# A symmetric product kept in PSUM between its sum and its multiplication, with the row sums on ScalarE

**Profile.** The page is one execution under the profiler, slowest core; times in us unless marked ns, Lnnn a source line. Parts: engine busy times, 40 slices in busy tenths (PEclk is TensorE's granted clock), DMA queues, the critical chain, the costliest instruction groups (busy, mean ns, idle before and its releaser), DMA issues.

```text
span 645.8 us, 15557 instructions
## 1 busy us (share of the span) xinstructions
PE 513.0 (79%) x5702; PEld 267.2 (41%) x5702; DVE 503.7 (78%) x1096; ACT 177.7 (28%) x331; POOL 382.5 (59%) x296
## 2 busy tenths in 40 slices
PE   5899899749498794968769695988949786797983
PEld 4454355334253442524435352534425343443441
DVE  4999679979967995959969699679969699693122
ACT  4433333123132221322223221322212231233432
POOL 0795167656956477645876469663876468664100
PEclk9755899958889696997969788897969879797998
DMA  8898789667938496666957869485956769330101
GB/s 268 299 360 258 256 296 325 229 222 276 318 125 287 156 316 230 214 214 223 296 202 253 266 218 296 167 291 163 334 201 214 251 240 328 140 103 2 33 1 34
DMA packets 104985, 143.75 MB, mean 223 GB/s; under 512 B 39376, under 2 KB 39376, under 8 KB 104912
## 3 DMA queue, kind: packets, MB, share of 16 engines
q1 hardware_dynamic: 88208, 138.56, 63.3%
q10 hardware_dynamic: 16704, 4.20, 2.9%
HBM read 138.54 MB, written 4.19 MB: 221 GB/s over the span
## 4 chain that ended last, share of the span: by engine, by line
DVE 41%; PE 29%; issue 19%; POOL 5%; ACT 2%; DMA 2%; DVEq 1%; POOLq 0%; SPq 0%; ACTq 0%
DVE s_store L674 20%; DVE s_store L661 14%; PE y L1046 11%; POOL colacc L609 5%; PE turned L1038 4%; PE y L1054 4%; PE mirror L976 4%; PE turned L990 2%; DVE x_scaled L704 1%; DMA w_ring<-in_adj_dram 1%; ACT back L855 1%; DVE d_half L698 1%; DVE squares L727 1%; DVE sums L721 1%; PE turned L942 1%
## 5 line engine op out<-in xcount | busy, mean ns | idle before, releaser
L609 POOL TENSOR_TENSOR colacc<-colacc,s_store 128x512 f32<-128x512 f32 (+3 forms) x221 | 280.6, 1270 | 82.6 <-DVE s_store L674 66.0
L674 DVE SCALAR_TENSOR_TENSOR s_store<-s_store,a_store 128x512 f32<-128x512 f32 (+1 forms) x320 | 272.6, 887 | 1.1 <-ACT a_store L824 0.5
L661 DVE TENSOR_TENSOR s_store<-mirror,w_ring 128x512 f32<-128x512 f32 (+1 forms) x320 | 179.2, 600 | 76.4 <-PE y L1054 62.1
L1046 PE MATMUL y<-s_store,x_scaled 128*64 128x512 f32 (+3 forms) x640 | 221.8, 590 | 1.6 <-DVE x_scaled L704 1.5
L855 ACT ACTIVATE back<-turned 128x512 f32<-128x512 f32 x240 | 131.8, 595 | 259.5 <-PE turned L1038 256.8
L1054 PE MATMUL y<-back,x_scaled 128*64 128x512 f32 (+3 forms) x576 | 199.6, 564 | 0.0
L976 PE MATMUL mirror<-ident,w_ring 64*128 64x64 f32 x2176 | 117.1, 246 | 40.4 <-DVE s_store L661 21.0
L976 PEld LDWEIGHTS mirror<-ident,w_ring 64*128 64x128 f32 x2176 | 95.4, 154 | 117.1 <-issue 76.5
L1038 PE MATMUL turned<-ident,s_store 64*128 64x64 f32 x1920 | 93.3, 241 | 50.1 <-ACT back L855 48.6
L1038 PEld LDWEIGHTS turned<-ident,s_store 64*128 64x128 f32 x1920 | 77.9, 152 | 93.6 <-issue 59.1
L600 POOL TENSOR_TENSOR colacc<-s_store 128x512 f32<-128x512 f32 (+1 forms) x32 | 36.5, 1139 | 124.9 <-DVE s_store L674 122.7
(11 more groups left out here) (70 smaller groups left out, 205.2 us busy)
## 6 DMA issues: line engine op xcount, KB each, us to landing
w_ring<-in_adj_dram SPq DMA_DIRECT2D x256, 512.0 KB, 6.5
x_in<-in_x_dram SPq DMA_DIRECT2D x8, 512.0 KB, 6.2
out_dram<-res ACTq DMA_DIRECT2D x7, 512.0 KB, 11.9
out_dram<-w_ring ACTq DMA_DIRECT2D x4, 128.0 KB, 2.1
res<-in_L_gnn_U_dram SPq DMA_DIRECT2D x1, 128.0 KB, 3.9
w_col<-in_L_gnn_w_scale_dram ACTq DMA_DIRECT2D x1, 0.5 KB, 3.3
```

What stands on the lines that cost most here:

```text
L609: pool.tensor_tensor(acc, acc, chunk, ALU.add).then_inc(cols_added, 1)
L661: dve.tensor_tensor(row_halves(s_store[:, at:at + width]), mirrored_chunk(parity, c), row_halves(w_blocks(m, k, col0 // P, KB)), ALU.add). ...
L674: dve.scalar_tensor_tensor(out=chunk, in0=chunk, scalar=1.0, in1=a_store[:, a0:a0 + width], op0=ALU.mult, op1=ALU.mult, accum_out=row_sums ...
L1046: pe.matmul(y[lane(J), J % 2, P * block0:SB], x_scaled[:, KB * I + k, :], s_store[:, at:at + SB - P * block0], start=first[J] == ("natural ...
```

**Timings so far.**

| what | value |
|---|---|
| time, median of 3 runs | 647.29 us (646.63 to 718.77) |
| the profiled execution | 647.62 us, its span 645.8 us |
| TensorE, busy in matmuls | 513.0 us, 79% of the span |
| VectorE | 503.7 us, 78% |
| GpSimd | 382.5 us, 59% |
| ScalarE | 177.7 us, 28% |
| chain that ended last | VectorE 41% (L674 20%, L661 14%), TensorE 29%, issue 19%, GpSimd 5% |
| VectorE L661 waited for TensorE's products L1054 | 62.1 us, 11 times |
| TensorE's turns L1038 waited for ScalarE's copies L855 | 48.6 us, 18 times |
| TensorE's turns L976 waited for VectorE's L661 | 21.0 us, 30 times |
| reciprocal of the degrees (L693), first and last of 8 | at 73.2 and 586.9 us, so 73.4 us a step |
| mean granted clock of TensorE | 0.850 |

**Computes.**

```python
B, N, C, R = 8, 2048, 64, 16            # adj: (8, 2048, 2048), x: (8, 2048, 64), U: (2048, 16)
Ws  = 0.5 * (adj + swapaxes(adj, -1, -2))
A   = sigmoid(U @ U.T)                  # the same for all 8 batches
K   = Ws * A[None]
deg = maximum(K.sum(axis=-1), 1e-12)
d   = rsqrt(deg)
K   = K * d[:, :, None] * d[:, None, :]
x   = layernorm(x + w_scale * einsum('bnm,bmc->bnc', K, x))      # over the 64 channels, eps 1e-5
```

**Change tried.** The sum is written back to the PSUM bank where the transposed block lies. The product with A reads it there and writes S to `s_store` as a plain `tensor_tensor`, without row sums. ScalarE reads each finished chunk of S with a `Copy` that accumulates its rows into `row_sums`, and throws the copied bytes away (`summed_row`). A bank pair of `mirror` is therefore free for the next turn after the product, no longer after the sum, and the wait for the old contents of `s_store` moves from the sum to the product. In the first step ScalarE's row sums follow its sigmoids with a lag of 6 chunks; in the others they stand behind its copies of each turn `t`, for chunks that are two turns `m` back. VectorE's sum over the four partial row sums is placed one turn later. In `ORDERS` some turns `m` are moved by one or two places.

```diff
+ROWS_LAG = 6
...
     "middle": """
-        m1 y0 m2 t0 t1 g0 g1 m3 t2 m4 g2 g3 t3 m5 g4 g5 m6 t4 g6 g7 m7 t5 g8 g9 t6 m8 g10 g11 m9 t7 g12 g13 m10
-        t8 g14 m11 g15 t9 g16 g17 t10 m12 g18 m13 g19 t11 m14 g20 g21 m15 t12 g22 m16 g23 m17 t13 g24 m18 g25
-        m19 t14 g26 a0 g27 t15 g28 g29 g30 s0 g31 s1""",
+        m1 y0 t0 m2 t1 g0 g1 m3 t2 g2 g3 m4 t3 g4 m5 g5 t4 m6 g6 g7 t5 m7 g8 g9 t6 g10 m8 g11 t7 m9 g12 g13 t8
+        m10 g14 g15 m11 t9 g16 g17 t10 g18 m12 m13 g19 t11 g20 m14 g21 m15 t12 g22 m16 g23 m17 t13 g24 g25 m18
+        m19 t14 g26 g27 a0 t15 g28 g29 g30 g31 s0 s1""",
...
+        summed_row = sbuf("summed_row", [P, SB // 2])[:, :].bitcast(mybir.dt.uint8)
...
             def add_mirror(b, parity, c):
...
+                chunk = mirrored_chunk(parity, c)
+                dve.tensor_tensor(chunk, chunk, row_halves(w_blocks(m, k, col0 // P, KB)), ALU.add).then_inc(summed, 1)
...
-                dve.tensor_tensor(row_halves(s_store[:, at:at + width]), mirrored_chunk(parity, c),
-                                  row_halves(w_blocks(m, k, col0 // P, KB)), ALU.add).then_inc(summed, 1)
...
-                chunk = s_store[:, at:at + width]
-                dve.scalar_tensor_tensor(out=chunk, in0=chunk, scalar=1.0, in1=a_store[:, a0:a0 + width], op0=ALU.mult, op1=ALU.mult,
-                                         accum_out=row_sums[:, KB * I + k, J:J + 1]).then_inc(s_ready, 1)
+                dve.tensor_tensor(row_halves(s_store[:, at:at + width]), mirrored_chunk(parity, c),
+                                  row_halves(a_store[:, a0:a0 + width]), ALU.mult).then_inc(s_ready, 1)
...
-                dve.wait_ge(s_ready, (p + 1) * NC)
+                dve.wait_ge(row_added_up, (p + 1) * NC)
...
-                        if m == 0 and has(b, 2):
+                        if m == 1 and has(b, 2):
                             sum_rows(p)
-                        if m == 1 and has(b, 2):
                             degrees(p)
...
+            def sum_row(b, parity, c):
+
+                _, I, J, k, _, width = CHUNKS[c]
+                if c == 0 and due(count := b):
+                    act.wait_ge(row_summed, count)
+                if due(count := b * NC + c - 1):
+                    act.wait_ge(row_added_up, count)
+                act.wait_ge(s_ready, b * NC + c + 1)
+                at = S_AT[parity, I, J, k]
+                act.activation(summed_row[:, SB * (c % 2):SB * (c % 2) + width], s_store[:, at:at + width], ACT.Copy,
+                               accum_out=row_sums[:, KB * I + k, J:J + 1]).then_inc(row_added_up, 1)
...
+                    if has(b, 0) and has(b, 1) and (kind == "t" or (kind, item) == ("s", 0)):
+                        turned_pairs = [m for what, m in order[:i] if what == "m"]
+                        ready = max(turned_pairs[-1] - MIRROR_PAIRS, 0) if turned_pairs else 0
+                        for c in range(2 * rows, NC if kind == "s" else 2 * ready):
+                            sum_row(b, parity, c)
+                        rows = max(rows, ready)
...
                 elif due(count := (b - step_before) * NC + 2 * n + 2):
-                    pe.wait_ge(summed, count)
+                    pe.wait_ge(s_ready, count)
```

More of the change, by code:

```diff
@@ L268 @@
     "second": """
-        t0 m0 m1 t1 g0 g1 t2 g2 g3 t3 g4 m2 m3 g5 t4 g6 g7 t5 g8 m4 m5 g9 t6 g10 g11 t7 g12 g13 m6 m7 t8 g14 g15
-        t9 g16 g17 t10 m8 m9 g18 g19 t11 g20 g21 t12 g22 m10 m11 g23 t13 g24 m12 g25 m13 t14 g26 m14 g27 m15 t15
-        g28 m16 g29 m17 g30 g31 m18 m19 a0 s0 s1""",
+        t0 m0 m1 t1 g0 g1 t2 g2 g3 t3 g4 m2 g5 m3 t4 g6 g7 t5 g8 m4 g9 m5 t6 g10 g11 t7 g12 g13 m6 t8 g14 m7 g15
+        t9 g16 g17 t10 m8 g18 m9 g19 t11 g20 g21 t12 m10 g22 g23 m11 t13 g24 m12 g25 m13 t14 g26 g27 m14 m15 t15
+        g28 g29 m16 g30 m17 g31 m18 m19 a0 s0 s1""",
     "middle": """
-        m1 y0 m2 t0 t1 g0 g1 m3 t2 m4 g2 g3 t3 m5 g4 g5 m6 t4 g6 g7 m7 t5 g8 g9 t6 m8 g10 g11 m9 t7 g12 g13 m10
-        t8 g14 m11 g15 t9 g16 g17 t10 m12 g18 m13 g19 t11 m14 g20 g21 m15 t12 g22 m16 g23 m17 t13 g24 m18 g25
-        m19 t14 g26 a0 g27 t15 g28 g29 g30 s0 g31 s1""",
+        m1 y0 t0 m2 t1 g0 g1 m3 t2 g2 g3 m4 t3 g4 m5 g5 t4 m6 g6 g7 t5 m7 g8 g9 t6 g10 m8 g11 t7 m9 g12 g13 t8
+        m10 g14 g15 m11 t9 g16 g17 t10 g18 m12 m13 g19 t11 g20 m14 g21 m15 t12 g22 m16 g23 m17 t13 g24 g25 m18
+        m19 t14 g26 g27 a0 t15 g28 g29 g30 g31 s0 s1""",
     "last": """
-        m1 y0 m2 t0 t1 g0 g1 m3 t2 m4 g2 g3 t3 m5 g4 g5 m6 t4 g6 g7 m7 t5 g8 g9 t6 m8 g10 g11 m9 t7 g12 g13 m10
-        t8 g14 m11 g15 t9 g16 g17 t10 m12 g18 m13 g19 t11 m14 g20 g21 m15 t12 g22 m16 g23 m17 t13 g24 m18 g25
+        m1 y0 t0 m2 t1 g0 g1 m3 t2 g2 g3 m4 t3 g4 m5 g5 t4 m6 g6 g7 t5 m7 g8 g9 t6 g10 m8 g11 t7 m9 g12 g13 t8
+        m10 g14 g15 m11 t9 g16 g17 t10 g18 m12 m13 g19 t11 g20 m14 g21 m15 t12 g22 m16 g23 m17 t13 g24 g25 m18
         m19 t14 g26 g27 t15 g28 g29 g30 g31 s0 s1""",
@@ L376, in propagate @@
         deg_turned = sem("deg_turned")
+        row_added_up = sem("row_added_up")
         row_summed = sem("row_summed")
@@ L499, in has, with order_name @@
             return not isinstance(b, int) or 0 <= b - lag < B
+        def order_name(b):
+            return ("first" if not has(b, 1) else "second" if not has(b, 2) else "end" if not has(b, 0) else
+                    "last" if not has(b, -1) else "middle")
         @block.sync
@@ L644, in add_mirror @@
             def add_mirror(b, parity, c):
-                u, I, J, k, col0, width = CHUNKS[c]
+                _, I, J, k, col0, _ = CHUNKS[c]
                 m = LOAD_OF[I, J]
@@ L650, in add_mirror, with times_a @@
                     dve.wait_ge(w_landed[m % W_SLOTS][k // 2], 16 * (b * (NL // W_SLOTS) + m // W_SLOTS + 1))
+                chunk = mirrored_chunk(parity, c)
+                dve.tensor_tensor(chunk, chunk, row_halves(w_blocks(m, k, col0 // P, KB)), ALU.add).then_inc(summed, 1)
+            def times_a(b, parity, c):
+                u, I, J, k, _, width = CHUNKS[c]
+                dve.wait_ge(summed, b * NC + c + 1)
+                if isinstance(b, int) and b == 0:
+                    dve.wait_ge(a_ready, c + 1)
                 if k == 0:
@@ L659, in add_mirror @@
                             dve.wait_ge(back_used, count)
-                at = S_AT[parity, I, J, k]
+                at, a0 = S_AT[parity, I, J, k], A_AT[I, J, k]
                 dve.tensor_tensor(row_halves(s_store[:, at:at + width]), mirrored_chunk(parity, c),
-                                  row_halves(w_blocks(m, k, col0 // P, KB)), ALU.add).then_inc(summed, 1)
[L664 to L672, removed]
-                chunk = s_store[:, at:at + width]
-                dve.scalar_tensor_tensor(out=chunk, in0=chunk, scalar=1.0, in1=a_store[:, a0:a0 + width], op0=ALU.mult, op1=ALU.mult,
-                                         accum_out=row_sums[:, KB * I + k, J:J + 1]).then_inc(s_ready, 1)
+                                  row_halves(a_store[:, a0:a0 + width]), ALU.mult).then_inc(s_ready, 1)
             def sum_rows(p):
-                dve.wait_ge(s_ready, (p + 1) * NC)
+                dve.wait_ge(row_added_up, (p + 1) * NC)
                 dve.tensor_reduce(out=row_sum[:, :], in_=row_sums[:, :, :], axis=AX.X, op=ALU.add)\
@@ L819, in _ @@
             act.wait_ge(table_loaded, 1)
[L821 to L825, removed]
             def copy_y(q, bank, done):
@@ L842, in copy_column_sums, with logistics @@
                 act.activation(back[:, back_slot(parity, 0), :], turned[:, 0, :], ACT.Copy).then_inc(col_copied, 1)
+            def sum_row(b, parity, c):
[8 more added lines that the diff above has]
+                               accum_out=row_sums[:, KB * I + k, J:J + 1]).then_inc(row_added_up, 1)
+            def logistics():
+                for c, (_, I, J, k, _, width) in enumerate(CHUNKS):
+                    act.wait_ge(a_logits, c + 1)
+                    a0 = A_AT[I, J, k]
+                    act.activation(a_store[:, a0:a0 + width], logit_bank(c)[:, 0:width], ACT.Sigmoid)\
+                        .then_inc(a_ready, 1)
+                    if c >= ROWS_LAG:
+                        sum_row(0, 0, c - ROWS_LAG)
+                for c in range(NC - ROWS_LAG, NC):
+                    sum_row(0, 0, c)
             def root_degrees(p):
@@ L891, in step @@
                     return
+                if not has(b, 1):
+                    logistics()
                 if has(b, 2):
@@ L896, in step @@
                     root_degrees(p)
-                    for _, tiles in GROUPS if has(b, 0) else END_GROUPS:
-                        for n, placed in tiles:
-                            copy_back(p, 1 - parity, n, placed, tiles[-1][0])
+                groups = GROUPS if has(b, 0) else END_GROUPS
+                order, rows = tensor_order(order_name(b)), 0
+                for i, (kind, item) in enumerate(order):
+                    if kind == "t":
```

(8 more changed lines are left out.)

**Effect.** New time over old: 0.9183, so faster.

The changed kernel takes 593.85 us (median of 4 runs, 592.3 to 595.13), the kernel before, beside it, 646.96 us: a ratio of 0.9183, 95% interval [0.9153, 0.9213]. The ratio leaves out one slow run of the kernel before, 718.77 us. The profiled execution has a span of 589.7 us against 645.8.

What follows compares the result with a forecast made beforehand. The prediction took TensorE, at 62 us a step, as the limit once VectorE fell to about 52. It took 42 us off seven steps and 2 us off the first: 647 - 44 = 603 us, 80% range 584 to 630.

Steps and rivals of the forecast that it cites:

- The product, with one operand in PSUM, at the cost of the sum: VectorE's product with A: reading one operand from PSUM, it was to cost what the sum costs, 600 ns instead of 887.
- 117 us off VectorE: VectorE's saving over 320 products, 320 x (887 + 78 - 600) ns of its 504 us, or 14.6 us a step.
- the 78 ns read of the accumulator: VectorE's read after each accumulating product, expected to go, saving 78 ns for each of 320 products.
- VectorE at 52 us a step, so TensorE, at 62 us, is the next limit: Middle steps: VectorE was to need about 52 us a step, making TensorE, at 62, the limit.
- 6 us in each of seven steps and 2 us in the first: The whole gain: 42 us over seven steps, and 2 us in the first, which loads with TensorE always busy.
- The tail at the step's end stays: End of each step: column sums, degrees and scaled x stay, so the 73.4 us step cannot fall by 14.6.
- ScalarE's 320 passes, some 190 us: ScalarE gains 24 us a step, stays near 46, is not the limit; copies to `back` can come one or two passes late.
- the way that the forecast named to the other side: TensorE's turns wait for copies behind ScalarE's passes, plus later bank release: 3 us more a step than VectorE returns, ending at 670 us.
- TensorE seldom meets the later release of the bank pairs: Bank pairs of `mirror` are freed about 1.3 us later; with VectorE ahead, TensorE should seldom meet this.

**Why the prediction was right, and where its terms were off.**

The main cause, stated outright: before, VectorE's product with A took both its inputs from SBUF while GpSimd was reading SBUF for the column sums, and often waited for GpSimd's adds. Reading one input from PSUM ended that: the 512-wide product fell from 982 to 676 ns, and with this part of the change and the new order of turns, but the row sums still on VectorE, the kernel took 578.48 us where it took 645.44 us before. With the new order of turns alone it took 639.79 us, and with the row sums moved to ScalarE as well, but the product still from SBUF, 652.1 us. With nothing changed in the kernel before but GpSimd's column adds cut to 32 columns it took 595.95 us. The 593.85 us of the whole change are that gain less what ScalarE's passes cost.

This is what the Trainium skill has in "SBUF — State Buffer", section "Who interferes with whom": VectorE and GpSimd share a pair of SBUF ports, a VectorE instruction with two SBUF inputs contends with a GpSimd instruction that reads SBUF, and one with at most one SBUF input (outside the 2-port modes) does not. The runs agree: 954 to 982 ns against 676 to 680 ns. The same section of the Trainium skill also says that whichever starts first gets the pair for its whole instruction and the other fully blocks; a product of 2.83 us that ended 0.55 us behind GpSimd's 2.80 us add agrees, an undisturbed one taking 0.68 us.

Point by point:

- **The product, with one operand in PSUM, at the cost of the sum, 600 ns for 887.** Right: 597 ns over all widths. The forecast said that a product's length depends on GpSimd, and that is what the runs show; it is held only when it meets an add, so the median was 681 ns before already and the longest 2841 ns, where it is 692 ns after. The Trainium skill's page "VectorE: DVE Perf Modes", in the section on the TRN2 errata, gives (N+151)/0.96 ns for an fp32 `tensor_tensor`; for N = 512 that is 691 ns, and the traces have 676 to 692.
- **117 us off VectorE.** Too much: it is 88 us. The failed term is the 78 ns read of the accumulator, 320 x 78 ns = 25 us. It runs beside the next instruction, and taking it away changed VectorE's busy time by 0.7 us (498.0 to 497.3) with the operand in SBUF and by 2.2 us (418.0 to 415.8) with it in PSUM. Moving the row sums off VectorE bought nothing there. The product itself gave what it should: its busy time fell by 94 us (272.6 to 178.2), and two short operations of the normalisation took 6 us of that back (below).
- **VectorE at 52 us a step, so TensorE, at 62 us, is the next limit.** Right about the engine: its share of the chain went from 29% to 65%. The figure of 62 was misread: 62.03 us were busy in an 80 us stretch, not in a step of 73.4 us. The 52 fits the same misreading (65.95 us of that stretch less 14.6). From 160 to 480 us TensorE was busy 246.38 of 320 us, which is 56.5 us a step; after, 269.72 of 320 us, or 55.4 of 65.7. VectorE was busy 267.52 of 320 us, or 61.4 us a step, and after 244.21, or 50.1. That 50.1 lies near the forecast 52 is luck: from 61.4 a saving of 14.6 would have led to 46.8, and the saving was 11.3. TensorE's floor lay 5.5 us lower than the forecast had it, which left more room than it saw.
- **6 us in each of seven steps and 2 us in the first.** Measured 7.7 and 2.0, and nothing in the last part. The 6 was a choice, not worked out, so that it came near is partly luck; it is the mis-sized term, by 7 x 1.7 = 12 us. In the profiled executions the gain is 56 us; between the medians it is 53 us, against the forecast 44, and 593.85 us lies in the range of 584 to 630. In the first step TensorE was taken as always busy; it was busy 65.61 of the first 80 us. The forecast had no term for the granted clock, whose mean rose from 0.850 to 0.879 while TensorE's matmuls took 13.2 us less; no run took that apart.
- **The tail at the step's end stays (column sums, degrees, scaled x).** Wrong for the column sums. The collisions had cost GpSimd too: its 512-wide accumulating adds fell from 1532 to 1280 ns, and its busy time from 382.5 to 330.6 us. At the end of a step TensorE waits for its last column sums; that wait fell from 20.4 to 4.3 us in all. The same wait was 3.5 us with the adds cut to 32 columns, and 20.5 us with the row sums on ScalarE but the product still from SBUF. This can be one reason why the step fell by more than 6 us; its share was not measured apart.
- **ScalarE's 320 passes, some 190 us, make its copies late at times but have no term in the sum.** The term was missing. ScalarE's busy time rose by 171 us, near the forecast 190, and it never became the limit, but the row sums made the kernel 15 us slower than it is with the same product and the row sums left on VectorE (593.85 against 578.48 us). With the passes cut to 32 columns the time was 587.35 us, and TensorE's wait for the copies to `back` 29.9 us instead of 36.8. With the row sums on VectorE that wait was 27.3 us. So the way that the forecast named to the other side (copies behind passes, turns behind copies) is real, but it is about 10 us, far from enough to end at 670 us. Another 6.7 us are longer matmuls, at a mean granted clock of 0.879 instead of 0.896; why is open.
- **TensorE seldom meets the later release of the bank pairs.** Right: TensorE's matmuls of these turns waited for VectorE 8.0 us in 9 waits, the longest 1.7 us, where it had been 21.0 us in 30. The new order list has a part in that: with the old one in the changed kernel it was 18.7 us in 8 waits. But with the old one the wait for the copies to `back` was 16.3 us instead of 36.8, and the kernel, at 589.89 us, was no slower.

**What to carry to other kernels.**

Where VectorE and GpSimd both work from SBUF, compare the mean of a VectorE instruction with its median and its longest (887, 681 and 2841 ns here): the gap was time spent behind the other engine, and an operand left in PSUM gave it back to both. Before moving an accumulation to an idle engine, look in the timeline at whether its read runs beside the next instruction; here it was free, and the move cost 2.3%: 593.85 us against 578.48. When busy time from a stretch of the trace is turned into a floor per step, scale it to the length of the step first.

**What the runs showed of the hardware that was not expected.**

- VectorE's accumulator read, 78 to 82 ns in the rows, adds next to nothing to the distance between two instructions: 0.61 us with it, 0.60 us without. ScalarE's 196 ns read costs little too: in the changed kernel one 512-wide row sum follows the next at 0.62 us, and its pass alone takes 0.63.
- Short operations with a single SBUF input can collide as well. The mean of one `tensor_scalar` over 128x16 in the normalisation rose from 175 to 765 ns, and another from 175 to 463. One of them began at 291.32 and ended at 292.39, 0.03 us behind two of GpSimd's adds. A third, which writes `d_half`, fell from 965 to 739 ns, so it depends on where in GpSimd's adds they fall. Groups by form, then the stretch, changed kernel:

```profile
L727 DVE TENSOR_SCALAR neg_mean<-sums 128x16 f32<-128x16 f32 x7 | 5.4, 765 | 0.2
L733 DVE TENSOR_SCALAR var<-squares 128x16 f32<-128x16 f32 x7 | 3.2, 463 | 0.2
```

```profile
289.72 2.64 POOL L617 TENSOR_TENSOR colacc<-colacc,s_store 128x512 f32<-128x512 f32 x2 [0.60 <-DVE s_store L678]
...
291.32 1.07 DVE L727 TENSOR_SCALAR neg_mean<-sums 128x16 f32<-128x16 f32 x1
```

The section "Who interferes with whom" of the Trainium skill's page "SBUF — State Buffer" lists `tensor_scalar` among the operations that can take the shared pair by a 2-port mode; the 765 and 463 ns agree. The two grew by 6 us in all.
